# A two-layer cross-attention kernel on eight cores: score products by turns of row groups, and a softmax with the keys on partitions in layer 1

### What is the reference?

```python
def layer0(x, c):                    # 16 heads of 64
    h = layernorm(x); x = attention(h, h, sa_wq, sa_wk, sa_wv, sa_wo) + sa_bo + x
    h = layernorm(x); x = attention(h, c, ca_wq, ca_wk, ca_wv, ca_wo) + ca_bo + x
    h = layernorm(x); p = h @ ff_w1 + ff_b1
    a, gate = p[..., :512], p[..., 512:]
    return (a * gelu(gate)) @ ff_w2 + ff_b2 + x
def layer1(x, c):                    # 16 heads of 8, biases on q, k and v
    h = layernorm(x); x = x + mha(h, h, sa_...)
    h = layernorm(x); x = x + mha(h, c, ca_...)
    h = layernorm(x); return x + gelu(h @ mlp_w1.T + mlp_b1) @ mlp_w2.T + mlp_b2
# attention: softmax(q k^T / sqrt(head size)) v, then the output projection
```

### Which lines change?

- Layer 0: two blocks are scored together (`P`), and their products alternate between rows 0 to 63 and 64 to 127. Three score banks instead of two; the output projection uses the side banks and is added to the residual in four parts instead of one. The lists that say which engine copies a transposed block and which normalises it are explicit: ScalarE copies 28 of 32 (16 before), VectorE normalises 19 of 32 (2 before). The first group of heads takes q and k in plain fp32.
- Layer 1: q is made once and multiplied by four masks, k is made once; the bias is added in that pass. All sixteen heads are scored in eight banks in two tasks of eight products, with four row groups by turns. The negated maxima are then put into the banks by a product with the identity, and the scores are computed again with keys on partitions (`E`). ScalarE takes the exponentials into `probsT` (`X`), so nothing is transposed. A column of ones beside the values gives the sums; VectorE transposes the products in 32x32 squares, divides, and transposes back (`V`).
- The context comes transposed, x in tile layout, the identity and the columns in one load; `vcols` and `qk_bias` are not loaded. The four orders are new, with other warm-up products.

```diff
+ACT_COPIES = frozenset((0, 1, 2, ..., 22, 24, 25, 26, 27, 29))      # 28 of 32
+DVE_NORMS = frozenset((0, 1, 3, 8, ..., 28, 30, 31))                # 19 of 32
-        score_bank = banks[0:2]
-        t_bank = banks[2:4]
-        pv_bank = banks[4]
-        o_bank = banks[5]
+        score_bank = banks[0:3]
+        t_bank = banks[3:5]
+        pv_bank = banks[5]
...
-                            r = HD0 * (i % 2)
                             for j in range(2):
-                                t = 2 * (i // 2) + j
-                                qh, ql = (x[r:r + HD0, t, tile * P:(tile + 1) * P] for x in (q_hi[cross], q_lo[cross]))
-                                kh, kl = (x[cross][r:r + HD0, t, :] for x in (k_hi, k_lo))
-                                last = split_product(o[:, j * S:(j + 1) * S], qh, ql, kh, kl)
+                                t = 2 * i + j
+                                for step in range(3):
+                                    for n in range(2):
+                                        r = HD0 * n
+                                        q = (q_lo if step == 2 else q_hi)[cross][r:r + HD0, t, tile * P:(tile + 1) * P]
+                                        k = (k_lo if step == 1 else k_hi)[cross][r:r + HD0, t, :]
+                                        last = mm(o[n][:, j * S:(j + 1) * S], q, k, start=(step == 0), stop=(step == 2))
                         else:
-                            for j, h in enumerate(heads_of(u, i)):
-                                c, r = h % 4, SLOT * (h // 4)
-                                last = mm(o[:, j * S:(j + 1) * S], q1[r:r + SLOT, c, :], k1[cross][r:r + SLOT, c, :],
-                                          start=True, stop=True, tile_position=(r, 0))
+                            for j in range(2):
+                                for n in range(4):
+                                    r = SLOT * n
+                                    last = mm(o[n][:, j * S:(j + 1) * S], q1[r:r + SLOT, 2 * i + j, :], k1[cross][r:r + SLOT, :],
+                                              start=True, stop=True, tile_position=(r, 0))
                         last.then_inc(scores_ready, 1)
+                    elif kind == "E":
+                        for n in range(2):
+                            pe.wait_ge(max_done, nth(max_done, "S", u, 2 * i + n))
+                            b = score_bank_of(g + n)[:, :].rearrange("p (t j c) -> p t j c", t=TT, j=2)
+                            for j in range(2):
+                                mm(b[:, :, j, :], neg_max1[:, g + n - 4 * BLOCKS, j:j + 1].to_broadcast([P, P]), ident2[:, :, :], start=(j == 0), stop=False)
+                        heads = heads1_of(i)
+                        for tt in range(TT):
+                            for n in range(2):
+                                group, copy = heads[2 * n]
+                                r = SLOT * group
+                                last = mm(score_bank_of(g + n)[:, tt * S:(tt + 1) * S], k1[cross][r:r + SLOT, tt * P:(tt + 1) * P],
+                                          q1[r:r + SLOT, copy:copy + 2, :], start=False, stop=(tt == 1), tile_position=(r, 0))
+                        last.then_inc(shifted, 1)
...
# ScalarE
+                    elif kind == "X":
+                        act.wait_ge(pv_done, nth(pv_done, *block_task("PV", g - 4)))
+                        act.wait_ge(shifted, nth(shifted, *block_task("E", g)))
+                        fn(probsT[:, g % 4, :, :].rearrange("p a b -> p (a b)"), score_bank_of(g)[:, :], ACT.Exp).then_inc(exp_ready, 1)
...
# VectorE
+                    elif kind == "q":
+                        for first, done in ((0, q1_first), (2, q1_last)):
+                            masks = cols[:, MASK + first:MASK + first + 2].unsqueeze(2).to_broadcast([P, 2, P])
+                            nc.vector.scalar_tensor_tensor(q1[:, first:first + 2, :], b[:, 0:P].unsqueeze(1).to_broadcast([P, 2, P]),
+                                                           cols[:, BQ1 + cross:BQ1 + cross + 1], masks, ALU.add, ALU.mult).then_inc(done, 1)
+                    elif kind == "V":
+                        dve.wait_ge(pv_done, nth(pv_done, "PV", u, 2 * i + 1))
+                        turned = pvT[:, i, :, :]
+                        nc.vector.transpose(turned.rearrange("p a b -> p (a b)"), banks[i][:, 0:2 * P]).then_inc(pv_turned, 1)
+                        nc.vector.reciprocal(rd1[:, i, :], turned[:, :, 8]).then_inc(den_inverted, 1)
+                        tt_op(turned[:, :, 0:8], turned[:, :, 0:8], rd1[:, i, :].unsqueeze(2).to_broadcast([P, 8, 8]), ALU.mult).then_inc(pv_scaled, 1)
+                        nc.vector.transpose(o_un[:, 2 * i:2 * i + 2, :].rearrange("p a b -> p (a b)"), turned.rearrange("p a b -> p (a b)"))\
+                            .then_inc(o_scaled, 1)
```

The end of TensorE's order, from the last block of layer 0 on:

```diff
-        o33 gate00 up00 down00 ln21 warm00 gate01 up01 warm00 warm00 warm00 ln30 down01 k41 k40 q41 ln31 q40 k42 k43 S40 v41 v40
-        S41 k50 S42 T40 S43 T41 k51 S44 v50 S45 T42 PV40 T43 S46 R40 vbias01 S47 T44 T45 R41 PV41 R42 T46 T47 PV42 R43 o40 PV43
-        o41 o42 o43 warm00 warm00 warm00 warm00 ln40 q50 q51 S50 warm00 warm00 warm00 warm00 S51 S52 T50 S53 T51 R50 S54 T52
-        PV50 S55 T53 R51 S56 T54 o50 PV51 S57 T55 o51 T56 R52 warm00 warm00 T57 PV52 warm00 R53 PV53 o52 o53 warm00 warm00
-        warm00 warm00 warm00 ln50 up10 warm00 up11 warm00 down10
+        T37 PV32 up00 o31 PV33 o32 o33 down00 ln21 k50 gate01 up01 down01 ln30 warm00 q40 v40 ln31 k40 k41 v41 P40 P41
+        E40 E41 E42 PV40 PV41 E43 PV42 PV43 warm40 o40 o41 warm40 ln40 warm40 warm40 warm40 q50 P50 P51 E50 E51 E52 PV50
+        PV51 E53 PV52 PV53 o50 o51 warm50 ln50 warm50 up10 warm50 up11 down10
```

More of the change, by code:

```diff
@@ L140, in signals_of @@
         return [("rd_ready", "dve", 1), ("normed_" + engine, engine, 1)]
+    if kind == "q" and u >= 4:
+        return [("side_ready", "pe", 1), ("q1_first", "dve", 1), ("q1_last", "dve", 1)]
+    if kind == "k" and u >= 4:
+        return [("side_ready", "pe", 1), ("k1_ready", "act", 1)]
     if kind in ("q", "k"):
-        return [("side_ready", "pe", 1)] + ([("qk_hi", "act", 1), ("qk_lo", "dve", 1)] if u < 4 else [("qk1_low", "act", 1), ("qk1_ready", "dve", 1)])
+        return [("side_ready", "pe", 1), ("qk_hi", "act", 1), ("qk_lo", "dve", 1)]
@@ L160, in signals_of, with releases_of, release_task @@
     }[kind]
[L163 to L178, removed]
+SIDE = ("ln", "q", "k", "v", "gate", "up", "down", "o")
+BANK1 = {("ln", 4, 0): 4, ("q", 5, 0): 5, ("ln", 5, 0): 4, ("up", 1, 0): 5, ("up", 1, 1): 6, ("down", 1, 0): 4,
+         ("o", 4, 0): 2, ("o", 4, 1): 3, ("o", 5, 0): 2, ("o", 5, 1): 3}
+WARM1_BANK = 7
+def releases_of(task):
     kind, u, _ = task
+    if kind == "q" and u >= 4:
+        return ("q1_first", "q1_last")
+    if kind == "k" and u >= 4:
+        return ("k1_ready",)
     if kind in ("q", "k"):
-        return "qk_lo" if u < 4 else "qk1_ready"
+        return ("qk_lo",)
+    if kind == "ln":
+        return ("h32_ready",)
+    if kind == "v":
+        return ("v_ready",) if u < 2 else ("v1_ready",)
     if kind == "up":
-        return "act0_ready" if u == 0 else "act1_ready"
-    return {"ln": "h32_ready", "ctx": "c_hi_ready", "v": "v_ready", "vbias": "bias_ready", "gate": "gelu", "down": "x_ready", "R": "r_ready"}[kind]
+        return ("act0_ready",) if u == 0 else ("act1_ready",)
+    return {"gate": ("gelu",), "down": ("x_ready",), "o": ("x_ready",)}[kind]
+def release_task(task):
+    return ("add",) + task[1:] if task[0] == "o" else task
 class Counts:
@@ L198, in __init__ @@
                         self.at[sig, task] = self.total[sig]
-        sides = [task for task in order["pe"] if is_side(task)]
+        sides = [task for task in order["pe"] if task[0] in SIDE and task not in BANK1]
+        self.last_sides = sides[-2:]
         for n, task in enumerate(sides):
@@ L202, in __init__, with heads1_of @@
             self.before[task] = sides[n - 2] if n >= 2 else None
[L203 to L206, removed]
+        values = [task for task in order["pe"] if task[0] == "PV"]
+        for n, task in enumerate(values):
+            self.before[task] = values[n - 1] if n else None
+        self.after = []
+        for n, task in enumerate(order["pe"]):
+            if task == ("warm", 0, 0):
+                self.after.append(next(t for t in order["pe"][n:] if t in sides))
 def block_task(kind, g):
     u, b = divmod(g, BLOCKS)
[L212 to L223, removed]
+    if kind == "P" and u >= 4:
+        return (kind, u, b // 4)
+    return (kind, u, b // 2 if kind in ("PV", "P", "E") else b)
+def heads1_of(i):
+    return [(2 * (i % 2) + n // 2, 2 * (i // 2) + n % 2) for n in range(4)]
 def build(nc, x_in, ctx_in, wqk_sa, wq_ca, wk_ca, wv0_sa, wv0_ca, wo0, w1_0, w2_0,
-          wqk1_sa, wq1_ca, wk1_ca, wv1_sa, wv1_ca, wo1, w1_1, w2_1, cols_in, qk_bias_in, rows_in, vcols_in, ident_in, out):
```

(137 more changed lines are left out.)

442 lines of the change are left out of this document (211 added, 231 removed).

### Where does the old version spend its time?

How to read it: one execution, slowest core, us unless ns; L and a number is a source line. 1 busy time by engine, 2 the same in 40 slices (tenths; PEclk the granted TensorE clock), 3 DMA queues, 4 the chain that set the end, 5 groups by cost and what they waited for, 6 DMA issues and landing times.

```text
span 189.9 us, 3551 instructions; the slowest of 8 cores (184.7 to 189.9 us)
## 1 busy us (share of the span) xinstructions
PE 175.0 (92%) x1230; PEld 136.3 (72%) x1230; DVE 95.6 (50%) x235; ACT 96.0 (51%) x296; POOL 51.0 (27%) x70
## 2 busy tenths in 40 slices
PE   7078999999999999999999899999999979899964
PEld 7047778788877987888888876644677848568854
DVE  0183666667544359655654565417155333746330
ACT  2127676777537558677764351454344213645511
POOL 2034594453415245455612211020000020000020
PEclk9999999999999999999999999955555795555887
DMA  5899998000000000000000000000000000000000
GB/s 81 190 315 242 315 373 277 4 5 0 0 3 0 0 3 2 0 5 0 0 3 0 3 2 0 0 3 0 0 0 2 3 0 0 0 0 3 0 0 14
DMA packets 4016, 8.79 MB, mean 46 GB/s; under 512 B 824, under 2 KB 1560, under 8 KB 3872
## 3 DMA queue, kind: packets, MB, share of 16 engines
q1 hardware_dynamic: 3600, 7.91, 14.3%
q10 hardware_dynamic: 288, 0.28, 1.1%
q0 software_dynamic: 112, 0.39, 0.9%
HBM read 8.51 MB, written 0.07 MB: 45 GB/s over the span
## 4 chain that ended last, share of the span: by engine, by line
PE 83%; issue 5%; DMA 4%; DVE 4%; POOL 1%; ACT 1%; DVEq 0%; ACTq 0%; POOLq 0%
PE bank L631 15%; PE bank L483 9%; PE bank L656 9%; PE bank L485 5%; PE bank L616 5%; PE bank L683 5%; PE bank L484 5%; PE bank L565 5%; PE bank L576 5%; PE bank L554 4%; DMA x_res<-in_x 4%; PE bank L496 3%; PE bank L661 2%; PE bank L720 2%; PE bank L536 2%
## 5 line engine op out<-in xcount | busy, mean ns | idle before, releaser
L772 ACT ACTIVATE probs<-bank,neg_max 128x256 f32<-128x256 f32 x96 | 44.5, 472 | 20.5 <-DVE neg_max L871 16.8
L871 DVE TENSOR_REDUCE neg_max<-bank 128x2 f32<-128x512 f32 x48 | 32.7, 687 | 25.6 <-PE bank L616 14.7
L458 POOL TENSOR_TENSOR probs<-probs,rd 128x512 f32<-128x512 f32 x30 | 31.0, 1041 | 33.5 <-DVE rd L875 33.4
L631 PE MATMUL bank<-ident,probs 128*128 128x128 f32 x192 | 35.9, 328 | 0.0
L631 PEld LDWEIGHTS bank<-ident,probs 128*128 128x128 f32 x192 | 25.8, 166 | 5.9 <-issue 3.6
L890 DVE COPY probsT<-bank 128x512 f32<-128x512 f32 x28 | 19.3, 688 | 9.2 <-PE bank L631 9.2
L483 PE MATMUL bank<-k_hi,q_hi 64*128 64x256 f32 x64 | 19.7, 330 | 0.4 <-DVE k_lo L857 0.4
L772 ACT ACTIVATION_READ_ACCUMULATOR probs<-bank,neg_max 128x1 f32 x96 | 19.3, 201 | 0.0
L656 PE MATMUL bank<-probsT,v 128*64 128x128 f32 x256 | 17.5, 279 | 0.0
L784 ACT ACTIVATE probsT<-bank 128x512 f32<-128x512 f32 x20 | 12.0, 600 | 10.7 <-PE bank L631 10.7
L484 PE MATMUL bank<-k_lo,q_hi 64*128 64x256 f32 x64 | 16.6, 278 | 0.0
(11 more groups left out here) (108 smaller groups left out, 261.9 us busy)
## 6 DMA issues: line engine op xcount, KB each, us to landing
wo_s<-in_wo SPq DMA_DIRECT2D x1, 1024.0 KB, 13.2
probsT<-in_wqk_sa SPq DMA_DIRECT2D x3, 256.0 KB, 8.3
wv_sa_s<-in_wv_sa SPq DMA_DIRECT2D x1, 512.0 KB, 8.1
wq_ca_s<-in_wq_ca SPq DMA_DIRECT2D x1, 512.0 KB, 12.4
wo_s<-in_wo SPq DMA_DIRECT2D x1, 512.0 KB, 13.2
vcols<-in_vcols SPq DMA_DIRECT2D x1, 512.0 KB, 14.4
w_0s<-in_w SPq DMA_DIRECT2D x1, 512.0 KB, 14.4
wqk_sa_s<-in_wqk_sa SPq DMA_DIRECT2D x1, 512.0 KB, 15.3
```

Source lines behind the costliest of these rows:

```text
L458: nc.gpsimd.tensor_tensor(probs[:, g % 4, :, :], probs[:, g % 4, :, :], rd[:, g % 4, :].unsqueeze(2).to_broadcast([P, 2, S]), ALU.mult).th ...
L631: last = nc.tensor.transpose(t_bank[g % 2][:, kb * 256 + j * P:kb * 256 + (j + 1) * P], probs[:, g % 4, j, kb * P:(kb + 1) * P], ident[:, :])
L772: last = fn(probs[:, g % 4, j, :], score_bank[g % 2][:, j * S:(j + 1) * S], ACT.Exp, bias=neg_max[:, g % 4, j:j + 1], accum_out=den[:, g % ...
L871: nc.vector.tensor_reduce(neg_max[:, g % 4, :], scores, AX.X, ALU.max, negate=True).then_inc(max_done, 1)
```

### How long did it take before?

| what | value |
|---|---|
| time, median of 3 runs | 193.99 us (193.73 to 194.17) |
| span of the profiled execution, slowest core | 189.9 us (cores: 184.7 to 189.9) |
| busy: TensorE, weight load, VectorE, ScalarE, GpSimd | 92%, 72%, 50%, 51%, 27% |
| L483, L484, L485 TensorE, scores of layer 0, x64 each | 19.7, 16.6, 16.5 us busy |
| L631 TensorE, transposes of probabilities, x192 | 35.9 us busy |
| L772 ScalarE, exponentials, x96 | 44.5 us busy |
| L871 VectorE, maxima, x48 | 32.7 us busy |
| granted TensorE clock from 128 to 142 us | 0.50 of full speed |

### Did it help?

Run time went down by 21.1%.

| | before | after |
|---|---|---|
| time, median of 5 runs each | 193.85 us (191.81 to 194.17) | 153.75 us (152.21 to 155.08) |
| ratio, after to before | | 0.7895 (95% interval 0.7822 to 0.7968) |
| span of the profiled execution (core 2 in both) | 189.9 us | 150.2 us |
| layer 0's first score product | 18.27 us | 16.36 us |
| layer 0's attention ends (last addition to the residual starts) | 105.50 us | 92.53 us |

What follows compares the result with a forecast made beforehand. The prediction took TensorE to bound layer 0 and layer 1's attention to stand on the chain for 66.6 us. Its terms, 12 + 1 + 8 + 17 = 38 us, led from 194 to 156 us, range 144 to 169.

Steps and rivals of the forecast that it cites:

- What bounds layer 0: Layer 0: TensorE bounds the kernel, busy for 77.6 of the 78 us from 17 to 95.
- score term: Layer 0: turns between row halves bring a score product from about 0.29 to about 0.19 us, some 20 us off TensorE.
- ScalarE as the next limit: Layer 0: twelve more copies at 0.60 us raise ScalarE's share from about 60 to 67 us, making it the next limit.
- 12 + 1: Expected gains: 12 us for layer 0 and 1 us for the shorter start.
- 8 + 17 us: Layer 1: 8 us less as keys and queries shrink to single products, 17 us less for both attentions, each taking 15 to 20.
- The eight maxima in a row: Layer 1's new attention: eight maxima in a row stay, 8 x 0.69 us.
- The second scoring: Layer 1's new attention: scores computed again with the maxima added, about 2.5 us for each two blocks at the lower clock.
- The strongest rival: Layer 0: TensorE, now waiting, gets half the clock; some 65 us of work doubles, ending near 205 us; slower given 0.04.

### Why was the prediction right, and where its steps were not?

The forecast was 156 us with a range of 144 to 169, and the kernel went from 193.85 to 153.75 us. The sum held, also by stages; some of its steps did not, and their errors cancelled, which was luck. Three things made most of the gain. In layer 0 the score products of the two row halves run at the same time, which takes 14.4 us off TensorE. In layer 1 the products of two rows that added the biases, 8.2 us on the chain, are gone; and TensorE's clock mostly stays at its full level, 0.89 of full speed in both attentions of the slowest core where it had been 0.56 and 0.58, which is worth an estimated 16.6 us.

- **What bounds layer 0: right.** TensorE was named as the limit. After the change it is still busy for 74.1 of 76 us there.
- **The size of the score term: wrong.** I read 0.29 us a product from busy time over count (the three groups give 0.275) and expected 0.19 us, 20 us in all. Busy time of a group counts overlaps with its neighbours' groups again: three groups of 19.7, 16.6 and 16.5 us were 28.8 us of time (32 blocks of 0.90 us). The timeline shows 0.90 us for six products before and 0.91 us for twelve after, 0.15 and 0.076 us each: it halved, and that is worth 14.4 us. The Trainium skill ("Perfetto Trace Analysis", section "Identifying the Most-Contended Engine") says that the busy share of matmuls does not measure well how close TensorE is to its limit, since they are pipelined. This case agrees: TensorE read as busy for 86.7 of 87 us before, and the same products then took 14.4 us less.
- **ScalarE as the next limit, taking 8 of 20 us away: wrong.** It rose to 63.1 us of 76, yet no matmul of TensorE waited for it there, and weight loads only for 0.9 us. From the first score to the attention's end layer 0 took 87.2 us before and 76.2 after, 11.1 us less; with the first score 1.9 us earlier, where I had 1, that is the measured 13.0. The other 3.3 of the 14.4 us are 1.9 us in which TensorE now stands idle and some 1.4 us of other work, as the new order begins the feed-forward products in that stage. A term too large and a loss too large gave 12 + 1 for 13.0.
- **The cause in layer 0, shown:** two row groups overlap when their blocks are scored next to each other, and a third score bank lets that happen without a wait. With the two blocks of a pair scored apart, everything else kept, the kernel took 168.34 us, 14.6 us more, and layer 0's attention ended at 105.40 us where the kernel before ended it at 105.50: without the overlap the new orders, the spread of copies and the third bank gain nothing there. With the pairs but two banks it took 184.92 us. The old kernel with paired blocks on its two banks took 195.88 us against 193.86, although TensorE's busy time fell by 15 us in 87. The turns themselves, named in the change, don't matter: with three products of one group ahead of three of the other, layer 0 ended within 0.1 us of the same time. Not run: the old orders with the pairs and a third bank, so how much of the new orders the gain needs is open.
- **Layer 1, 8 + 17 us: right in size, wrong in cause.** From the end of the feed-forward to the end of the second attention the chain took 66.8 us before and 41.5 us after, 25.3 less. The stretch ahead of the first score went from 7.6 to 4.6 us, where I had 8 us for queries and keys; but the products for the cross-attention's keys, 7.3 us on the chain, stood inside the old self-attention's 31.1, so this is no fair measure of that term. The attentions went from 31.1 and 23.0 to 16.1 and 16.3 us, 21.7 where I had 17. I put all of it down to work that goes, and had the new scoring run at the lower clock. At that clock the term would have failed: the new cross-attention took 21.95 us at 0.63, where I had 15 to 20, and the old one took 21.8 at 0.61. At full clock the old self-attention, without its bias products, took 16.7 us and the new one 14.9. The 1.8 us between them are about the 2.1 us of key products for the cross-attention that the old one also holds. So at like clocks the new shape as such shows no gain in either. The products of two rows that added the biases stood on the old chain with 8.2 us, 3.3 of them inside the self-attention; without them the old kernel took 180.33 us against 191.51. What is left of the attentions' gain is the clock: 21.7 - 3.3 - 1.8 = 16.6 us, an estimate from these rows.
- **Two terms of the new attention.** The eight maxima in a row, 5.5 us in the sum, take 4.9 us on VectorE but run beside TensorE's products: on core 1 only one weight load waits for them in the self-attention, for 0.2 us. The second scoring takes 1.72 us for two blocks at full clock and 3.16 at the lower one, where I had 2.5.
- **The strongest rival, half the clock in layer 0 and some 205 us: didn't occur.** The granted clock is 1.00 from 16 to 92 us. Even the old kernel with paired blocks, TensorE idle for 15 of 87 us, was granted 1.00 there; with two banks in the new one, idle for a quarter, it was 0.92.
- **What stays open:** why the clock stays up in layer 1. Leaving out layer 1's warm-up products cost 1.4 us, so they are not the main reason. Without the old kernel's bias products three of the four cores that ran undisturbed kept the full clock through the self-attention, where all had lost it by 124 us before; whether the few rows did it, or the shorter work, wasn't separated. How the 25.3 us divide between clock and work is therefore an estimate. Worked out from span times one minus mean clock, times two, a core spent 52 us at the low level before and 14 us after, on average over the eight.

### What carries over to other kernels?

For products of half the rows, what counted here is that the other half's products stood beside them on TensorE, each half with a bank of its own; then check that a pair leaves a bank free for the block being read, or the waits take all of it back. Price a product by the distance of starts in the timeline, not by a group's busy time. Before crediting a new shape, compare both shapes at the same granted clock; cores of one run often offer both levels.

### What did the runs show of the hardware?

- The overlap of row groups doesn't follow the order of issue: with products of rows 0 to 63 issued three at a time, the other group's first starts together with the first of them. The Trainium skill ("TensorEngine Tiling (Array Packing)", section "Key Properties") says that different tiles can load weights and multiply in parallel; the trace agrees, with 0.91 us for twelve products where six alone took 0.90.
- Four row groups gave no more than two. Layer 1's 32 passes of 32 rows take 2.01 us at full clock on core 1, 0.063 us each, where layer 0's passes of 64 rows start two every 0.12 us; a pass has 256 columns in both. In the second scoring, where two groups write different banks by turns between products over all rows, 8 such passes take 1.06 us, 0.13 us each: no overlap shows, so being neighbours isn't always enough. Why is open.
- The clock falls on each core at a time of its own: in the kernel before between about 115 and 124 us, during layer 1's query and key products or just behind them. TensorE had hardly been idle ahead of the fall: on core 2, where it came at 122.8 us, it was busy for 9.8 of the 10 us before 123.
